# A decoder layer with two experts of eight a token: six batches grouped by expert in device memory, two left on all experts

## The chip, the cores and the metric

The kernel runs on one core of one Trainium2 chip, as one program without a loop in hardware: all steps are written out by Python. The metric is the device time of one execution in microseconds (us). TensorE (PE) multiplies, VectorE (DVE) and ScalarE (ACT) move results out of PSUM and work on them, GpSimd (POOL) does small element-wise work in SBUF, SyncE (SP) issues most transfers (DMA). Each engine takes its own instructions in order and waits on semaphores.

## What is computed

One layer on x, 8 batches of 112 tokens of width 256: linear attention with random features, cross attention to 375 context rows, and a mixture of eight experts of which each token uses two. After each comes the residual and a normalization.

```python
x = _layernorm(x + _L0_attn_ref(x, ...))                    # A: 16 heads, exp features
x = _layernorm(x + _L0_xattn_ref(x, ctx, ctx, mask, ...))   # B: softmax over 375 rows
logits = jnp.einsum('nh,eh->ne', xt, router_w)
scores, expert_idx = jax.lax.top_k(softmax(logits), 2)      # then scaled to sum 1
h = jnp.einsum('nh,ehd->end', xt, up_proj)                  # 8 experts, 256 -> 512
hidden = silu(h[..., :256]) * h[..., 256:]
out_e = jnp.einsum('end,edh->enh', hidden, down_proj)       # 256 -> 256
out = jnp.einsum('ne,enh->nh', gate, out_e)                 # gate is 0 but for two experts
x = _layernorm(x + out)
```

## The kernel before

One batch is one tile of 112 token rows. Its work is named by four letters. A is the first attention (`a_qk` to `a_pack`), a chain that goes through all engines. B is the second: sixteen score maxima on VectorE (`b_max`), their transposition (`b_shift`), twelve units of scores and exponentials (`b_unit`), and six groups of products with the values (`b_values`). T normalizes, projects, transposes x and makes the router's logits. C is the routing (`c_route1` to `c_route7`) and the experts: U is half of an up projection (`c_up`, L582), V and H make the hidden values (`hidden`, L947 and L955; `low`, L1049), D is a down projection (`c_down`, L600), and G adds its result times the gate, which is 0 for experts not chosen (`gated`, L935). All eight experts are computed for every batch.

A matmul of experts is done with three half-precision products (high and low part of either side), so an expert's up half is twelve matmuls of 128x112, and its down projection six of 112x256. The expert weights come in float32 and are split into two halves by ScalarE and VectorE (W, `w_split`, L753 and L978).

The order is written by hand in three texts, HEAD, MAIN (four times) and TAIL. Each engine takes the steps that it has, in the order of the text. Two batches are in flight, a third in its T or C steps: maxima of batch b stand beside A of batch b + 1, and the experts of earlier batches stand between all of them. The maxima and the units share two PSUM banks (`psc`), T uses the bank of the values (`ppv`). SyncE issues loads, and twelve transfers that spread the split keys of a batch over partitions (`spread_keys`), in the order of its own loop; a transfer that waits holds up all behind it.

Of the kernel before, what the change touches and what calls it, by code (L numbers as in the profile page):

```python
# [11 lines left out]
F32 = mybir.dt.float32  # L12
# [23 lines left out]

VALUE_PARTS = (KT * D, D)
TAIL_PARTS = (KT * D, D, KT * D, D, KT * E)
SMALL_PARTS = (2 * KT, 4 * M, 128, 2 + E + 1)

# [5 lines left out]
SPLITS = [f"split{e}" for e in range(E)]  # L46

# [6 lines left out]
    A.qk A.high A.v A.k_features A.q_features A.low A.kv A.read A.normalize W.0 A.turn A.output W.1 A.apply A.pack  # L54
    B.max0 B.max1 A.high A.low A.qk B.max2 B.max3 A.v B.max4 B.max5 B.max6 B.max7 B.max8 B.max9 B.max10 B.max11 W.2
    W.3 A.k_features B.max12 B.max13 A.q_features A.kv B.max14 B.max15 A.read B.shift A.normalize W.4 A.turn
    A.output W.5 B.unit0 B.unit1 B.unit2 B.unit3 B.unit4 A.apply B.values0 B.unit5 B.unit6 B.values1 B.values2
    B.unit7 B.unit8 B.unit9 A.pack W.6 B.values3 B.unit10 B.unit11 B.gather A.qk B.values4 B.values5 T.normalize
    B.max0 B.max1 A.v B.max2 B.max3 W.7 T.turn A.k_features B.max4 T.output B.max5 A.q_features B.max6 B.max7 A.kv
    T.apply B.max8 B.max9 T.turn_x A.high A.read B.max10 U B.max11 B.max12 U B.max13 A.normalize T.logits B.max14  # L60
    B.max15 U U A.turn B.shift C.route1 C.route2 V V A.low H A.output U C.route3 C.route4 V U B.unit0 B.unit1 U U
    B.unit2 A.apply B.unit3 C.route5 V C.route6 C.route7 V H U B.values0 B.values1 B.unit4 H B.unit5 U D B.unit6
    B.unit7 U B.unit8 G B.values2 B.values3 H B.unit9 A.pack U U G B.unit10 B.unit11 B.gather D B.values4 H
    B.values5 V B.max0 B.max1 D B.max2 T.normalize H B.max3 U B.max4 U T.turn A.qk B.max5 B.max6 A.high T.output A.v
    B.max7 B.max8 A.k_features G B.max9 B.max10 T.apply A.q_features B.max11 B.max12 D B.max13 T.turn_x A.kv B.max14
    B.max15 U A.read G B.shift V V A.normalize T.logits D H H A.turn C.route1 G A.low U G B.unit0 D A.output B.unit1
    B.unit2 D B.unit3 U G B.unit4 V B.values0 B.values1 B.unit5 U U C.route2 A.apply C.route3 G C.route4 C.route5
    B.unit6
"""
MAIN = """  # L70
    V B.unit7 D A.pack H H B.unit8 U U B.unit9 G V C.route6 B.values2 B.values3 C.route7 U U B.unit10 B.unit11 V D
    B.gather U B.max0 B.max1 A.qk G B.values4 B.values5 B.max2 H H A.v B.max3 A.high U B.max4 U B.max5 D T.normalize
    B.max6 B.max7 A.k_features B.max8 B.max9 T.turn U G B.max10 T.output B.max11 B.max12 V A.q_features A.kv V
    B.max13 T.apply U H B.max14 D U U B.max15 T.turn_x A.read H B.shift V G A.normalize U D A.turn G A.low G B.unit0
    V T.logits H B.unit1 D A.output B.unit2 B.unit3 D H U U D B.values0 B.values1 B.unit4 B.unit5 G G U A.apply U
    C.route1 C.route2 V C.route3 G C.route4 C.route5 B.unit6
"""
TAIL = """
    V B.unit7 H D A.pack U B.unit8 B.unit9 H G B.values2 B.values3 C.route6 U B.unit10 B.unit11 U U H H B.values4
    B.values5 C.route7 V B.gather V B.max0 B.max1 D G B.max2 U B.max3 T.normalize B.max4 B.max5 D T.turn B.max6  # L80
    B.max7 U G B.max8 B.max9 V T.output U H U B.max10 H B.max11 V D T.apply U G U B.max12 B.max13 U T.turn_x G D
    B.max14 B.max15 U T.logits D B.shift H U U B.unit0 D B.unit1 U V B.unit2 V G B.unit3 D B.values0 B.values1
    C.route1 H B.unit4 G G B.unit5 U C.route2 U V B.unit6 B.unit7 D V C.route3 C.route4 U U H H B.unit8 C.route5 U G
    C.route6 C.route7 B.values2 B.values3 B.unit9 H D B.unit10 B.unit11 B.gather V U G V G G B.values4 B.values5 H U
    D T.normalize U U T.turn D V V G H T.output G U D U T.apply H H U V D G T.turn_x U G D H V T.logits C.route1 G
    C.route2 D U U C.route3 C.route4 U C.route5 V H C.route6 D U U U G V D U H U V U G H D C.route7 G V H G V U G D
    U U G H D V V U G U D G H H V U U G D H G G D D
# [3 lines left out]
def steps_of(*texts):  # L91

    lists = {"U": UPS, "D": DOWNS, "V": HIDDEN, "G": GATED, "H": SPLITS}
    seen = {}
    for name in " ".join(texts).split():
        n = seen[name] = seen.get(name, -1) + 1
        if name in lists:
            yield "C", lists[name][n % len(lists[name])], n // len(lists[name])
        else:
            yield *name.split("."), n  # L100
# [36 lines left out]
def build(nc, x_both, ctx_cols, ctx_rows, mask, w_q, w_k, w_v, w_tail, w_experts, consts, out):  # L137
    with ExitStack() as ctx:
# [86 lines left out]
        ee = sb("ee", [T, 2])  # L225
        es = sb("es", [T, 1])
        er = sb("er", [T, 1])
        gg = sb("gg", [T, 2])
        g01 = sb("g01", [T, 2, E])
        gate = sb("gate", [T, 2, E])  # L230

# [905 lines left out]
```

## Time and profile before

| what | us |
|---|---|
| median of three runs | 339.49 |
| lowest and highest of them | 338.69, 341.0 |
| the profiled execution | 337.9 |
| span of its instructions | 336.1 |
| TensorE busy | 303.3 |
| VectorE busy | 241.4 |
| ScalarE busy | 184.7 |
| GpSimd busy | 101.2 |

The span runs from the first to the last instruction in the trace; what is left of the execution's time lies around it. A busy time is the union of an engine's instructions. Matmuls overlap, so the time of one in a list by form is longer than its share of the engine; in the chain of waits a piece is what it adds.

### The profile page before, as it was taken

How to read it: one execution, taken by the hardware profiler on the slowest of the kernel's cores; microseconds unless marked ns; L12 is line 12 of the kernel's file. 1: busy time of each engine (PE TensorE's matmuls, PEld its weight loads, DVE VectorE, ACT ScalarE, POOL GpSimd, SP SyncE). 2: the span in 40 equal slices, each digit the busy share in tenths (PEclk: the TensorE clock that was granted, in tenths of full speed). 3: DMA queues.
4: the chain of work that ended last, by engine and by line, in shares of the span. 5: the costliest groups of instructions: out<-in, count | busy, mean ns of one | idle time of the engine just before them, and what ended most of it. 6: DMA issues, size and time to landing. Idle time of an engine off the chain costs nothing.

```text
span 336.1 us, 10388 instructions
## 1 busy us (share of the span) xinstructions
PE 303.3 (90%) x4080; PEld 260.7 (78%) x4080; DVE 241.4 (72%) x621; ACT 184.7 (55%) x411; POOL 101.2 (30%) x173
## 2 busy tenths in 40 slices
PE   5463876899999999999999999999999999999992
PEld 4341644667988899889987999799979988899991
DVE  5526675498857877777878686867787799577863
ACT  2352547874775664655663675466556552573340
POOL 7222051214222322252224321523043233133331
PEclk9695698999999999999999999999999999999997
DMA  7688042740123021402140123002100210000000
GB/s 258 232 235 280 14 127 76 224 128 2 31 68 104 2 54 33 125 2 52 38 125 2 32 54 99 33 8 66 57 11 4 53 34 2 2 2 18 2 16 14
DMA packets 14210, 22.84 MB, mean 68 GB/s; under 512 B 2321, under 2 KB 10577, under 8 KB 14161
## 3 DMA queue, kind: packets, MB, share of 16 engines
q1 hardware_dynamic: 13138, 21.27, 21.3%
q10 hardware_dynamic: 1024, 0.92, 0.9%
q8 instruction: 32, 0.52, 0.7%
q14 instruction: 16, 0.13, 0.1%
HBM read 16.60 MB, written 0.92 MB: 52 GB/s over the span
## 4 chain that ended last, share of the span: by engine, by line
PE 81%; DVE 8%; issue 4%; ACT 3%; POOL 2%; DMA 1%; POOLq 0%; ACTq 0%; SPq 0%; DVEq 0%
PE pu L582 21%; PE pd L600 12%; PE ps L519 6%; PE ppv L507 6%; PE ps L487 5%; PE pa L390 5%; PE pa L410 4%; PE pa L417 3%; DVE mx L849 3%; PE pa L462 3%; PE pa L428 3%; PE pa L439 2%; PE ppv L546 2%; PE ps L496 2%; PE pa L399 2%
## 5 line engine op out<-in xcount | busy, mean ns | idle before, releaser
L849 DVE TENSOR_REDUCE mx<-ps 112x1 f32<-112x375 f32 x128 | 65.4, 540 | 16.2 <-PE ps L487 16.0
L1049 POOL TENSOR_TENSOR hd_l<-hd,hd_h 128x224 f16<-128x224 f32 x64 | 40.0, 629 | 108.6 <-ACT hd_h L738 104.8
L582 PE MATMUL pu<-x2h,wex_l 128*128 128x112 f16 x512 | 67.1, 213 | 0.4 <-DVE hd L955 0.4
L582 PE MATMUL pu<-x2h,wex_h 128*128 128x112 f16 x512 | 67.0, 213 | 0.0
L582 PE MATMUL pu<-x2l,wex_h 128*128 128x112 f16 x512 | 67.0, 213 | 0.0
L695 ACT ACTIVATE pr<-ps 125x448 f32<-125x448 f32 x96 | 48.6, 543 | 19.0 <-PE ps L519 16.0
L582 PEld LDWEIGHTS pu<-x2h,wex_l 128*128 128x128 f16 x512 | 41.4, 98 | 4.3 <-issue 1.6
L935 DVE SCALAR_TENSOR_TENSOR acc<-pd,gate,acc 112x256 f32<-112x256 f32 x56 | 26.9, 481 | 21.4 <-PE pd L600 21.1
L727 ACT ACTIVATE th<-pu 128x224 f32<-128x224 f32 x64 | 22.9, 357 | 33.6 <-PE pu L582 32.6
L487 PE MATMUL ps<-kp,qp 128*112 128x375 f16 x128 | 37.8, 342 | 2.7 <-ACT qp L679 1.2
L582 PEld LDWEIGHTS pu<-x2h,wex_h 128*128 128x128 f16 x512 | 37.6, 98 | 0.0
L582 PEld LDWEIGHTS pu<-x2l,wex_h 128*128 128x128 f16 x512 | 37.6, 98 | 0.0
L519 PE MATMUL ps<-qp,kp 128*125 128x224 f16 x192 | 30.7, 270 | 1.3 <-ACT pr L695 1.3
L738 ACT CAST hd_h<-hd 128x224 f16<-128x224 f32 x64 | 23.5, 378 | 12.0 <-DVE hd L955 10.7
L955 DVE SCALAR_TENSOR_TENSOR hd<-w,pu 128x224 f32<-128x224 f32 x64 | 24.8, 387 | 3.0 <-POOL hd_l L1049 0.9
L947 DVE SCALAR_TENSOR_TENSOR w<-th,pu 128x224 f32<-128x224 f32 x64 | 24.3, 380 | 3.6 <-ACT th L727 3.3
L600 PE MATMUL pd<-wex_h,hd_l 128*112 128x256 f16 x128 | 24.7, 274 | 2.1 <-DVE acc L935 1.0
L1015 POOL TENSOR_SCALAR kf<-kf 128x512 f32<-128x512 f32 x16 | 12.7, 796 | 42.3 <-ACT kf L646 42.2
L600 PE MATMUL pd<-wex_h,hd_h 128*112 128x256 f16 x128 | 24.4, 273 | 0.0
L600 PE MATMUL pd<-wex_l,hd_h 128*112 128x256 f16 x128 | 24.4, 273 | 0.0
L487 PEld LDWEIGHTS ps<-kp,qp 128*112 128x112 f16 x128 | 15.6, 131 | 11.3 <-DVE mx L849 6.1
L519 PEld LDWEIGHTS ps<-qp,kp 128*125 128x125 f16 x192 | 19.7, 139 | 5.7 <-ACT pr L695 2.6
(124 smaller groups left out, 585.2 us busy)
## 6 DMA issues: line engine op xcount, KB each, us to landing
wex<-in_w_experts SPq DMA_DIRECT2D x8, 768.0 KB, 5.5
vx<-in_ctx_rows SPq DMA_DIRECT2D x8, 408.0 KB, 3.2
kc<-in_ctx_cols SPq DMA_DIRECT2D x8, 375.0 KB, 4.3
kp<-kc_h SPq DMA_DIRECT2D x64, 46.9 KB, 2.0
x_both_in<-in_x_both SPq DMA_DIRECT2D x8, 240.0 KB, 3.6
kp<-kc_l SPq DMA_DIRECT2D x32, 46.9 KB, 2.4
out<-yo ACTq DMA_DIRECT2D x8, 112.0 KB, 1.9
tail_in<-in_w_tail SPq DMA_DIRECT2D x1, 776.0 KB, 7.2
```

The source lines that it names most:

```text
L487: nc.tensor.matmul(psc[h % 2][0:T, 0:S2], qp[:, p, h // 2, h % 2], kp[:, p, h // 2], start=True, stop=True).then_inc(max_mm.sem, 1)
L519: mm = nc.tensor.matmul(psc[u % 2][0:CH, n * 2 * T:(n + 1) * 2 * T], kp[:, p, 2 * q + n, c * CH:(c + 1) * CH], qp[:, p, 2 * q + n].rearran ...
L582: mm = nc.tensor.matmul(pu[e % 2][:, m * T:(m + 1) * T], ws[:, e, c:c + 128], xs[:, p, k], start=(n == 0), stop=(n == 3 * KT - 1))
L600: mm = nc.tensor.matmul(pd[0:T, 0:D], hs[:, e % NH, k * T:(k + 1) * T], ws[:, e, c:c + D], start=(n == 0), stop=(n == 5))
L695: nc.scalar.activation(pr[:, u % NP], psc[u % 2][0:CH, 0:4 * T], ACT.Exp, scale=1.0 / 16.0).then_inc(p_ready.sem, 1)
L727: nc.scalar.activation(th[:, e % 2], pu[e % 2][:, 0:2 * T], ACT.Tanh, scale=0.5 / WSCALE).then_inc(th_ready.sem, 1)
L738: nc.scalar.copy(hd_h[:, e % NH], hd[:, e % 2]).then_inc(hd_high.sem, 1)
L849: nc.vector.tensor_reduce(mx[:, h:h + 1], psc[h % 2][0:T, 0:S2], AX_X, ALU.max).then_inc(max_ready.sem, 1)
L935: nc.vector.scalar_tensor_tensor(out=acc[:, e % 2], in0=pd[0:T, 0:D], scalar=gate[:, p, e:e + 1], in1=prev, op0=ALU.mult, op1=ALU.add).the ...
L947: nc.vector.scalar_tensor_tensor(out=w1[:, e % 2], in0=th[:, e % 2], scalar=1.0, in1=pu[e % 2][:, 0:2 * T], op0=ALU.add, op1=ALU.mult).the ...
L955: nc.vector.scalar_tensor_tensor(out=hd[:, e % 2], in0=w1[:, e % 2], scalar=1.0 / WSCALE ** 2, in1=pu[e % 2][:, 2 * T:4 * T], op0=ALU.mult ...
L1049: nc.gpsimd.tensor_tensor(hd_l[:, e % NH], hd[:, e % 2], hd_h[:, e % NH], ALU.subtract).then_inc(hd_low.sem, 1)
```

## The change

Batches 0 to 5 no longer compute all experts. After routing, a matmul with a triangle of ones (`c_rank`) counts for each token how many earlier ones chose the same expert, and `c_place` makes from it a row number in a table in device memory, `grouped`, which has a region of 672 rows for each expert. `c_scatter` writes the token's row there twice, with two indirect transfers issued by GpSimd. When all six batches are there, `c_table` works out for 19 blocks of 112 rows which expert each belongs to and where it starts. SyncE reads the row from that table (`value_load`) and loads the block; TensorE reads the weights' offset (`pe.value_load` in `s_up`) and multiplies with weights addressed by it; the result goes back to the same rows. `s_gather` fetches the two results of each token, again with indirect transfers, `s_combine` and `s_finish` add, normalize and give them out. Regions are first filled with zeros (`fill`).

Batches 6 and 7 keep the steps U, V, H, D, G. The maxima of batches 0 to 6 use the banks `pu`, the T steps of batches 0 to 5 the bank `pd`. The low part of the keys (`a_low`) and of the packed queries move from VectorE to GpSimd. Expert weights are loaded and split over six batches instead of at the start. HEAD, MAIN and TAIL are written anew.

```diff
+SORTED = 6
+REGION = SORTED * T
+BLOCKS = (2 * SORTED * T + E * (T - 1)) // T
+EXPERT_LOADS = {1: (0, 1, 2), 2: (3,), 3: (4,), 4: (5,), 5: (6,), 6: (7,)}
+FILLS = {2: (0, 1), 3: (2, 3), 4: (4, 5), 5: (6, 7, 8)}
 MAIN = """
-    V B.unit7 D A.pack H H B.unit8 U U B.unit9 G V C.route6 B.values2 B.values3 C.route7 U U B.unit10 B.unit11 V D
...
+    B.values3 B.max0 B.max1 B.values4 C.route3 C.route4 C.route5 C.route6 C.route7 B.values5 B.max2 B.max3 A.qk
+    B.max4 C.rank B.max5 B.max6 C.place A.v B.max7 B.max8 W A.low A.k_features B.max9 B.max10 A.q_features B.max11
+    B.max12 T.normalize B.max13 A.kv B.max14 T.turn B.max15 A.read B.shift A.normalize T.output A.turn B.unit0
+    B.unit1 A.output B.unit2 B.unit3 T.apply B.values0 B.unit4 B.unit5 B.values1 B.unit6 A.apply B.unit7 T.turn_x
+    B.values2 B.unit8 B.unit9 A.pack B.unit10 T.logits B.unit11 C.route1 C.route2 B.gather A.high
 """
...
+        def max_banks(b):
+            return pu if b < B - 1 else psc
+        def tail_bank(b):
+            return pd if b < SORTED else ppv
...
+            def load_block(j, at):
+                if j == 0:
+                    sp.wait_ge(scattered, 2 * 16 * SORTED)
+                if j >= NX_S:
+                    sp.wait_ge(xst_mm.sem, xst_mm.at(j - NX_S))
+                sp.dma_start(xb[:, j % NX_S], grouped[bass.ds(at, T)]).then_inc(block_in[j % NX_S], 16)
+            def store_block(j, at):
+                sp.wait_ge(ys_ready.sem, ys_ready.at(j))
+                sp.dma_start(grouped[bass.ds(at, T)], ys[:, j % 2]).then_inc(block_out[j % 2], 16)
...
+            sp.wait_ge(table.sem, table.at(0))
+            rows, LAG = {}, 4
+            for j in range(BLOCKS + LAG):
+                if j < BLOCKS:
+                    rows[j] = sp.value_load(where[0:1, 0, j:j + 1], min_val=0, max_val=E * REGION + REGION - T)
+                    load_block(j, rows[j])
+                if j >= LAG:
+                    store_block(j - LAG, rows.pop(j - LAG))
...
+            def s_up(j, p):
+                where_weights[j] = pe.value_load(where[0:1, 1, j:j + 1], min_val=0, max_val=(E - 1) * EW)
+                pe.wait_ge(xsl_ready.sem, xsl_ready.at(j))
...
+                for ws, xs in ((wl_flat, xs_h), (wh_flat, xs_l), (wh_flat, xs_h)):
+                    for k in range(KT):
+                        mm = nc.tensor.matmul(pu[p][0:T, 0:2 * DE], xs[:, p, k], ws[:, bass.ds(weights(j) + k * 2 * DE, 2 * DE)],
+                                              start=(n == 0), stop=(n == 3 * KT - 1))
+                        n += 1
+                mm.then_inc(sup_mm.sem, 1)
...
+            def s_down(j, p):
+                pe.wait_ge(hsl_ready.sem, hsl_ready.at(j))
...
+                for hs, ws in ((hs_l, wh_flat), (hs_h, wl_flat), (hs_h, wh_flat)):
+                    for k in range(KT):
+                        mm = nc.tensor.matmul(pd[0:T, 0:D], hs[:, p, k], ws[:, bass.ds(weights(j) + KT * 2 * DE + k * D, D)],
+                                              start=(n == 0), stop=(n == 5))
...
+            def c_scatter(b, p):
+                pool.wait_ge(x2_ready.sem, x2_ready.at(b))
+                pool.wait_ge(place.sem, place.at(b))
+                if b == 0:
+                    pool.wait_ge(zeroed, 16 * (E + 1))
+                for n in range(2):
+                    nc.gpsimd.indirect_dma_start(grouped, bass.IndirectOffsetOnAxis(row[:, b, n:n + 1], 0), x2[:, b], None,
+                                                 ).then_inc(scattered, 16)
+            def s_gather(b, p):
+                if b == 0:
+                    for n in range(2):
+                        pool.wait_ge(block_out[n], 16 * ((BLOCKS + 1 - n) // 2))
+                pool.wait_ge(accs_ready.sem, accs_ready.back(b, 2))
+                for n in range(2):
+                    nc.gpsimd.indirect_dma_start(yg[:, p, n], None, grouped, bass.IndirectOffsetOnAxis(row[:, b, n:n + 1], 0),
+                                                 ).then_inc(gathered.sem[p], 16)
```

The last text, TAIL, places the steps so: the six scatters and the table beside maxima of batch 6 and attention A of batch 7; the 19 blocks (`S.turn_x`, `S.up`, `S.turn`, `S.down`) beside the units of batch 6 and all of B of batch 7; then U, V, H, D, G of batches 6 and 7 with the gathers and combines of batches 0 to 5.

## Rows read from the trace of the kernel before

**Rows 1.** The page, busy time: us, share of the span, instructions of each engine.

```profile
PE 303.3 (90%) x4080; PEld 260.7 (78%) x4080; DVE 241.4 (72%) x621; ACT 184.7 (55%) x411; POOL 101.2 (30%) x173
```

**Rows 2.** Busy time by stretches, cut at starts of A.qk: length, busy us, clock, DMA.

```profile
0.00:34.64 34.64, 17.29 (x100) 12.42 (x101) 16.52 (x21) 12.85 (x22) 13.27 (x20) 0.76 0.75 247
34.64:65.88 31.24, 24.37 (x218) 16.84 (x217) 20.34 (x34) 19.34 (x32) 8.13 (x8) 0.88 0.37 112
166.85:202.95 36.10, 35.94 (x513) 31.79 (x512) 27.51 (x77) 21.32 (x50) 10.79 (x20) 1.00 0.19 50
238.74:331.00 92.26, 89.73 (x1338) 80.87 (x1337) 69.84 (x200) 45.44 (x114) 27.81 (x51) 1.00 0.07 17
331.00:336.10 5.10, 0.09 (x1) 0.00 (x0) 1.51 (x4) 0.00 (x0) 0.74 (x2) 0.63 0.08 23
```

**Rows 3.** Chain of waits through one steady period: start us, us added, piece.

```profile
166.69 0.16 PE ps L487
168.62 0.89 PE ppv L507 x32
172.99 0.44 PE ppv L534 x4
176.74 0.86 PE ppv L546 x4
182.24 1.18 PE pu L582 x24
183.58 0.19 PE ppv L552 x2
184.71 0.95 PE ps L496 x16
186.83 0.66 PE pd L600 x6
187.68 0.20 PE ps L519 x2
187.88 0.37 PE ppv L563 x8
```

**Rows 4.** Timeline of the last experts and finish: start us, us, instruction, idle before.

```profile
328.28 0.38 DVE L947 SCALAR_TENSOR_TENSOR w<-th,pu 128x224 f32<-128x224 f32 x1
328.69 0.39 DVE L955 SCALAR_TENSOR_TENSOR hd<-w,pu 128x224 f32<-128x224 f32 x1
...
331.13 0.48 DVE L935 SCALAR_TENSOR_TENSOR acc<-pd,gate,acc 112x256 f32<-112x256 f32 x1 [1.26 <-PE pd L600]
331.65 0.43 DVE L773 BATCH_NORM_STATS2 stc<-acc 112x6 f32<-112x256 f32 x1
332.11 0.18 DVE L775 BATCH_NORM_AGGREGATE mvc<-stc 112x2 f32<-112x6 f32 x1
...
333.32 0.41 DVE L779 TENSOR_SCALAR yo<-acc,mvc,rsc 112x256 f32<-112x256 f32 x1 [1.02 <-POOL rsc L1010]
```

**Rows 5.** Groups by line and form: busy us, mean ns, idle before.

```profile
L849 DVE TENSOR_REDUCE mx<-ps 112x1 f32<-112x375 f32 x128 | 65.4, 540 | 16.2 <-PE ps L487 16.0
L978 DVE SCALAR_TENSOR_TENSOR wex_l<-wex,wex_h 128x1536 f16<-128x1536 f32 x8 | 13.9, 1748 | 3.6 <-ACT wex_h L753 3.5
L1036 POOL TENSOR_TENSOR x1b<-x,tail_in 128x256 f32<-128x256 f32 x8 | 5.8, 728 | 0.0
```

**Rows 6.** GpSimd beside weight splits (timeline), and its usual durations (by tile, by line).

```profile
45.12 3.51 POOL L1015 TENSOR_SCALAR kf<-kf 128x512 f32<-128x512 f32 x2 [14.75 <-ACT kf L646]
58.94 1.60 POOL L1008 TENSOR_SCALAR rsa<-mva 128x1 f32<-128x1 f32 x1 [7.53 <-DVE mva L775]
L1008 POOL TENSOR_SCALAR rsa<-mva x8: 190/190/1605, 28.1 to 263.4; 128x1 f32<-128x1 f32 x8
L1015 POOL TENSOR_SCALAR kf<-kf x16: 617/617/2812, 16.0 to 248.1; 128x512 f32<-128x512 f32 x16
```

**Rows 7.** Transfers: issue of one load (timeline); KB each, median us to landing.

```profile
57.54 0.37 SPq L323 DMA_DIRECT2D x_both_in<-in_x_both  x1
wex<-in_w_experts SPq DMA_DIRECT2D x8, 768.0 KB, 5.5
out<-yo ACTq DMA_DIRECT2D x8, 112.0 KB, 1.9
```

More of the change, by code:

```diff
@@ L46 @@
 SPLITS = [f"split{e}" for e in range(E)]
+WEIGHTS = [str(e) for e in range(E)]
 LOOPS = 4
 HEAD = """
[L54 to L67, printed above, removed]
@@ L68 @@
-    B.unit6
+    A.qk A.v A.high A.low A.k_features A.q_features A.kv A.read A.normalize A.turn A.output A.apply A.pack A.high
+    A.low B.max0 B.max1 W A.qk B.max2 B.max3 B.max4 B.max5 A.v B.max6 B.max7 W A.k_features B.max8 B.max9
+    A.q_features B.max10 B.max11 B.max12 B.max13 B.max14 B.max15 A.kv B.shift A.read A.normalize B.unit0 B.unit1
+    A.turn B.unit2 A.high A.low A.output B.unit3 B.unit4 A.apply B.values0 B.unit5 B.values1 B.unit6 B.unit7
+    B.values2 B.unit8 B.unit9 A.pack B.values3 B.values4 B.unit10 B.unit11 C.router B.gather B.max0 B.max1 A.qk
@@ new lines @@
+    B.max7 B.max8 A.low T.turn T.output B.max9 A.q_features B.max10 B.max11 C.scatter A.kv T.apply B.max12 B.max13
+    T.turn_x A.read B.max14 B.max15 T.logits A.normalize C.route1 C.route2 A.turn C.scatter B.shift C.route3
+    C.route4 C.route5 C.route6 C.route7 C.rank C.place C.table A.output W B.unit0 B.unit1 B.unit2 B.unit3 B.values0
+    B.values1 B.unit4 B.unit5 A.apply B.unit6 A.pack B.values2 B.unit7 S.turn_x B.values3 B.unit8 B.unit9 S.turn_x
+    S.up B.unit10 S.turn_x B.unit11 S.up S.turn B.gather B.max0 B.max1 B.values4 B.values5 S.turn_x S.turn S.down
@@ L356, in _ @@
             load_mask_row(0, 0)
-            for e in range(2):
-                sp.dma_start(wex[:, e % NX], w_experts[:, e]).then_inc(experts_in[e], 16)
             load_x(1, 1)
@@ L611, in _ @@
                 ("T", "output"): b_output, ("T", "turn_x"): b_turn_x, ("T", "logits"): b_logits,
+                ("C", "rank"): c_rank, ("S", "turn_x"): s_turn_x, ("S", "up"): s_up, ("S", "turn"): s_turn, ("S", "down"): s_down,
             } | {("B", f"max{h}"): b_max(h) for h in range(H)} | {("B", f"unit{u}"): b_unit(u) for u in range(QUADS * NC)}
@@ L997, in _ @@
                 ("C", "route5"): c_route5, ("C", "route6"): c_route6, ("C", "route7"): c_route7, ("C", "finish"): c_finish, ("C", "store"): c_store,
+                ("C", "place"): c_place, ("C", "router"): c_router, ("C", "table"): c_table, ("S", "turn_x"): s_turn_x, ("S", "up"): s_up, ("S", "turn"): s_turn,
+                ("S", "combine"): s_combine, ("S", "finish"): s_finish,
             } | {("W", str(e)): w_split(e) for e in range(E)}
```

424 lines of the change are left out of this document (340 added, 84 removed).

## The prediction

> **What bounds the kernel now.** I read the busy shares first: TensorE works 303.3 of 336.1 us, VectorE 241.4 [rows 1]. A share is an average, so I cut the span where A.qk of each batch starts [rows 2]. The reader is to see three stages there. Up to 34.64 us the first batch runs alone and TensorE is half idle. From 34.64 to 65.88 us the second batch enters; no expert matmul runs yet, and one batch takes 31.24 us with TensorE busy for 24.4. From there on experts fill every hole: in the period from 166.85 to 202.95 us TensorE is busy for 35.94 of 36.10 us. So the steady stage is bound by TensorE, and the chain of waits through it is nothing but TensorE pieces [rows 3]. In it one expert costs 1.18 us up and 0.66 us down, so eight experts take 14.7 us and the attention work of a batch the other 21.4.
>
> **What is removed.** Six batches lose their experts: 6 x 14.7 = 88 us of TensorE. In their place stand 19 blocks. In a block `s_up` has six matmuls of 512 columns; the six `pd` matmuls take 0.66 us for 256 columns each [rows 3], so twice that, 1.32 us; `s_down` costs 0.66, and two pairs of transposes 0.19 each: 2.36 us, or 44.8 for all. TensorE's bill falls by about 43 us. That would be the gain if TensorE stayed full. It can't: the blocks need the router's result of all six batches, since `load_block` waits for the sixth scatter, and so the holes of the attention stage, which experts fill today, stay empty. I therefore rebuild the span stage by stage.
>
> **Attention stage.** One period needs 21.4 us of TensorE. VectorE had 27.5 [rows 2], less eight times (0.38 + 0.39 + 0.48) for an expert and 1.0 for the finish [rows 4], leaves 16.5; keys and packing leave it for GpSimd (about 1.4), five small operations for the places (each like the 0.18 of [rows 4], about 1.0) and one weight split of 1.75 [rows 5] come: about 18. ScalarE is below both. None of these sets the period; the serial chain A.qk to A.pack does, through all engines, and the next batch's maxima wait for its end. The nearest measured period without experts is the 31.24 us of [rows 2]. It holds four splits (1.75 us each on VectorE) where the new order has one. Beside a split GpSimd's feature pass took 3.51 us for two, where one takes 0.62 at best, and its inverse root 1.60, where 0.19 is usual [rows 6]; three splits fewer give back about 3.7. The clock was 0.88 there, which is 3.7 us of lost TensorE time, of which I give back 2.5. The T steps of the previous batch come in (2.1 us of TensorE, about 3 with its routing on VectorE): plus 2.5. The maxima now use banks of their own, so they needn't wait for the exponentials; I count it in the T steps' favour. That makes 31.2 - 3.7 - 2.5 + 2.5 = 27.5. Bounds: 22 us below, if TensorE could be kept full; 31 above, the measured row as it is.
>
> The start: 34.6 now, less 1.0 for the split that no longer holds up the inverse root: 33.6. First period: 27.5 less the T steps (2.5), plus a second split (1.0) and the cold clock (2.5), 28.5; second, without a split, 26.5; four at 27.5. So A.qk of the last batch starts at 33.6 + 28.5 + 26.5 + 110 = 198.6 us, where it is 238.7 now [rows 2]: 40 us gained.
>
> **From there to the first block.** T of batch 5, its routing, rank and place, the scatter, and the table of 12 small dependent operations (about 0.2 us each, as those) come before a block can be loaded, beside attention A of the last batch. I take the rest of a period (24) and the table's 2.4: 26 us, to 224.6. The scatters are indirect transfers on GpSimd, which no row shows. Bounds for one issue: 0.37 us, the issue of a plain load, and 1.9 us, a small transfer until it has landed [rows 7]. Twelve scatters and twelve gathers are 4.4 to 46 us; GpSimd is busy 10.8 us of 36 [rows 2], so I take 1 us each and let them lie beside other work. If that cover is gone, k features of the last batch wait behind the early scatters. The fills (9 x 688 KB) and expert loads go through SP's queue between loads of later batches, and ahead of the next key spread; DMA was used to 19% in a steady period [rows 2], so I cost them nothing; uncovered, a fill is about the 5.5 us of an expert load [rows 7], and maxima wait.
>
> **Block stage.** TensorE: 44.8 for blocks; from batch 7 sixteen maxima of 0.16, the shift 0.95, twelve units of 0.20 and six value groups of 0.89: 11.2; the last four units of batch 6, 0.8 (its values fall ahead of the first block or beside its loading); T of batch 6, 0.44 + two pairs of 0.19 + 0.86 + 0.37 = 2.1 [rows 3]: 59 in all. New is a register load on TensorE's queue in every `s_up` (`pe.value_load`), and matmuls addressed by that register. No row shows one. Below: nothing, when earlier matmuls still fill the array; above: 1.9 us, a small transfer and back. The nearest row is a command of a queue, 0.37 us; I take 0.2, half of it, because while the maxima run VectorE is loaded as heavily as TensorE: 19 x 0.2 = 4. Together 63, to 287.6.
>
> **Dense stage.** Two batches with all experts are 29.4 us of TensorE and T of batch 7 another 2.1. VectorE has more: 16 x (0.38 + 0.39 + 0.48) = 20.0, two finishes of 1.0, six combines of two 0.48 operations, statistics 0.43 + 0.18 and an output of 0.41, 2.0 each = 12 [rows 4], T and routing about 5: 39 us. VectorE sets this stage, where TensorE does now. To 326.6, and the last chain from the last expert on is 5.1 us as now [rows 2]: 331.7 us of span. The run before was 337.9 us with a span of 336.1, so 1.8 lie around it: 333.5, rounded up to 334. After A.qk of the last batch the kernel now takes 97.4 us, and will take about 133: 36 of the 40 us are given back.
>
> **Rivals.** (a) *The attention stage packs to 24 us a batch.* For it: TensorE at 21.4 and the maxima's own banks. Against: the maxima alone are 16 x 0.5 us on VectorE [rows 5], and the chain through A is serial after them. Six periods at 3.5 less: 313. Chance 0.16.
>
> (b) *TensorE pays for the register loads in full: slower.* If each block waits 1 us instead of 0.2, 19 x 0.8 = 15 us more: 349; at 1.9 us 366. It decides for slower (over 343 us) from 0.7 us a block. For it: `s_up` stands behind short steps (0.19 or 0.66 us of array work) that cannot cover a longer load. Against: in a stage with waits for ScalarE and VectorE, a load may fall into one. Chance 0.26. The Trainium skill bears on this (DMA: Bandwidth & Descriptors, Latency and other measured facts): it gives a floor of about 600 ns for a tensor load. By that the loads would be an estimated 11 us instead of 4, and the sum 341; no row of this trace shows a load, and the sum above does not use it.
>
> (c) *GpSimd becomes the late one.* Scatters at 1.9 us ahead of the last batch's features, gathers ahead of the low parts of `hd`, and the two operations moved to it (the key split by the 0.73 us for 256 columns of [rows 5] about 2.1 us): +10, 344. Against: GpSimd's 30% share. Chance 0.10.
>
> (d) *The clock falls in the attention stage*, where TensorE is no longer full. For it: 0.76 and 0.88 in the two stages of [rows 2] that have no experts, with TensorE busy 50% and 78%. Against: 21.4 of 27.5 is 78% without a cold part, and the holes are short. One cold fifth of every period adds about 2 us: 346. Chance 0.08.
>
> The case summed above has the rest, 0.40, with a range of its own of 328 to 342.
>
> **How the numbers follow.** A measurement of this kernel tells about 1% from no change: under 336.1 is faster, over 342.9 slower. Of the likeliest case's 0.40, some 0.26 lie below 336, 0.12 within 1% and 0.02 above. With (a) faster comes to 0.43, with the shallow ends of (b) to (d) 0.45; same to 0.18; slower to 0.37. The range runs from a little above (a) to a little beyond the 1 us of (b): 316 to 354, which leaves out the deeper end of each.
>
> **What would show it.** Right: starts of A.qk 26 to 29 us apart with TensorE 75 to 80% busy between; first block near 225; about 3.3 us a block with everything beside it; VectorE the fuller engine in the last 40 us. Wrong: periods of 24 or 31; idle time of TensorE's weight load that is put to issue or its own sequencer in front of `s_up` (b); first block after 235, or `hd` low parts waiting behind gathers (c); a granted clock below 0.95 between 70 and 200 us (d).

## The result, and the profile after

The changed kernel takes 326.96 us, median of four runs (325.91 to 328.01), beside 340.25 us for the kernel before on the same chip: a ratio of 0.963, 95% interval 0.958 to 0.968. Forecast were 334 us, and a change of 1 to 2%; it is 3.7%. The profiled execution has a span of 324.8 us, 331.7 were summed.

Busy shares of the changed kernel, from its page (us, share of the span, instructions):

```profile
PE 278.3 (86%) x2958; PEld 208.5 (64%) x2958; DVE 217.7 (67%) x585; ACT 178.9 (55%) x392; POOL 117.5 (36%) x168
```

TensorE lost 25 us against [rows 1], not the 43 of the bill: a steady period keeps it busy for 23.2 us where 21.4 were taken, and the block stage for 63.7 where 59 were. The stretches, cut as in [rows 2] where A.qk of a batch starts and then at the first block, the first dense expert and the last chain (length, then busy us and count of PE, PEld, DVE, ACT, POOL, then clock, DMA share, GB/s):

```profile
0.00:33.50 33.50, 17.39 (x100) 12.39 (x101) 12.27 (x17) 9.99 (x20) 14.74 (x25) 0.78 0.63 215
33.50:59.80 26.30, 22.11 (x235) 15.91 (x235) 15.64 (x30) 17.38 (x31) 9.30 (x11) 0.96 0.17 47
59.80:85.80 26.00, 24.66 (x290) 17.36 (x289) 16.45 (x46) 16.73 (x38) 6.03 (x11) 1.00 0.56 148
109.90:134.00 24.10, 23.18 (x275) 17.01 (x274) 18.35 (x53) 17.75 (x36) 8.89 (x12) 1.00 0.55 159
182.20:210.74 28.54, 22.56 (x218) 15.81 (x217) 23.20 (x71) 16.94 (x32) 18.38 (x22) 0.93 0.31 88
210.74:277.23 66.49, 63.71 (x527) 47.14 (x528) 39.15 (x109) 34.07 (x97) 1.43 (x3) 0.95 0.20 59
277.23:319.70 42.47, 35.15 (x508) 31.86 (x505) 36.31 (x103) 12.85 (x38) 27.78 (x43) 1.00 0.20 56
319.70:324.80 5.10, 0.00 (x0) 0.00 (x0) 1.58 (x5) 0.00 (x0) 1.51 (x4) 0.78 0.16 48
```

The reader is to see where the forecast left the track: the fourth of these rows stands for four periods, each 24.1 us with TensorE busy for 23.2 of them, where 27.5 were summed.

| stage | forecast us | measured us |
|---|---|---|
| start | 33.6 | 33.5 |
| second, third period (the forecast's first, second) | 28.5, 26.5 | 26.3, 26.0 |
| four periods | 27.5 each | 24.1 each |
| A.qk of the last batch at | 198.6 | 182.2 |
| from there to the first block | 26 | 28.5 |
| block stage | 63 | 66.5 |
| dense stage | 39 | 42.5 |
| last chain | 5.1 | 5.1 |

So 16.4 us more than forecast were won in the attention stage (2.2 + 0.5 + 4 x 3.4 + 0.1 at the start), and 2.5 + 3.5 + 3.5 = 9.5 given back behind it; 331.7 - 16.4 + 9.5 = 324.8.

Two questions follow: why a period takes 24.1 us, and what sets each of the three stages behind it. In every experiment below, the kernel before ran beside the edited one, and ratios are to it; a total without an interval is that of a single run. The second period took 26.3 us at a clock of 0.96 in this profile and 29.3 at 0.80 in another of the same kernel, with the same instructions, so where an edit acts in one stage I read that stage, not the total.

### The profile page after: what moved, and what is told of

Same layout as the page of the kernel before. It is cut to its first block, busy times and chain, and to the rows that moved or that the text cites. A ratio compares the mean times of both kernels' runs of the same rounds, so it can differ in the third digit from the quotient of the medians.

```text
span 324.8 us, 8404 instructions
## 1 busy us (share of the span) xinstructions
PE 278.3 (86%) x2958; PEld 208.5 (64%) x2958; DVE 217.7 (67%) x585; ACT 178.9 (55%) x392; POOL 117.5 (36%) x168
## 4 chain that ended last, share of the span: by engine, by line
PE 44%; issue 21%; DVE 20%; POOL 9%; ACT 3%; DMA 1%; POOLq 0%; SPq 0%; DVEq 0%; ACTq 0%
DVE mx L1054 6%; PE pa L489 5%; PE ppv L611 4%; PE pu L588 4%; PE ps L624 4%; PE pu L719 3%; PE pa L561 2%; PE pa L509 2%; POOL grouped L1386 2%; DVE wex_l L1286 2%; PE pa L527 2%; PE pu L766 2%; PE pa L538 2%; PE pa L516 2%; PE pd L786 2%
## 5 line engine op out<-in xcount | busy, mean ns | idle before, releaser
L1054 DVE TENSOR_REDUCE mx<-pu 112x1 f32<-112x375 f32 x112 | 56.4, 540 | 7.4 <-PE pu L588 7.1
L588 PE MATMUL pu<-kp,qp 128*112 128x375 f16 x112 | 33.3, 346 | 6.7 <-DVE mx L1054 4.7
L1374 POOL TENSOR_TENSOR hd_l<-hd,hd_h 128x224 f16<-128x224 f32 x16 | 10.3, 654 | 44.8 <-ACT hd_h L925 44.5
L611 PE MATMUL ppv<-pr,vx 125*17 125x112 f32 x768 | 26.1, 264 | 0.0
L1346 POOL TENSOR_TENSOR kc_l<-kc,kc_h 128x750 f16<-128x750 f32 x8 | 12.5, 1558 | 33.5 <-ACT kc_h L826 33.4
L489 PE MATMUL pa<-x_both_in,wqk 128*128 128x112 f32 x128 | 18.4, 306 | 4.4 <-DMA wqk<-in_w_q 4.4
L489 PEld LDWEIGHTS pa<-x_both_in,wqk 128*128 128x128 f32 x128 | 18.2, 222 | 4.5 <-issue 4.4
L509 PE MATMUL pa<-small_in,qk 128*112 128x256 f32 x64 | 17.0, 414 | 4.1 <-ACT qk L818 4.1
L766 PE MATMUL pu<-x2h,wex_l 128*128 128x112 f16 x128 | 16.8, 213 | 0.8 <-DVE hd L1267 0.8
L766 PE MATMUL pu<-x2l,wex_h 128*128 128x112 f16 x128 | 16.8, 213 | 0.0
L766 PE MATMUL pu<-x2h,wex_h 128*128 128x112 f16 x128 | 16.7, 213 | 0.0
```

Source lines behind the costliest of these rows:

```text
L489: mm = nc.tensor.matmul(pa[0][:, (n * KT + c) * T:(n * KT + c + 1) * T], wqk[:, n, k, c * 128:c * 128 + 128], xc[:, p, k], start=(k == 0), ...
L509: mm = nc.tensor.matmul(pa[i][0:T, (t % 2) * 256:(t % 2) * 256 + 256], qk[:, 1, t], orf, start=True, stop=True)
L588: nc.tensor.matmul(max_banks(b)[h % 2][0:T, 0:S2], qp[:, p, h // 2, h % 2], kp[:, p, h // 2], start=True, stop=True).then_inc(max_mm.sem, 1)
L611: mm = nc.tensor.matmul(ppv[32 * j:32 * j + V1, q * T:(q + 1) * T], vx[0:CH, p, c, 4 * q + j], pr[:, u % NP, j * T:(j + 1) * T], start=(c ...
L766: mm = nc.tensor.matmul(pu[e % 2][:, m * T:(m + 1) * T], ws[:, e, c:c + 128], xs[:, at % 2, k], start=(n == 0), stop=(n == 3 * KT - 1))
L1054: nc.vector.tensor_reduce(mx[:, h:h + 1], max_banks(b)[h % 2][0:T, 0:S2], AX_X, ALU.max).then_inc(max_ready.sem, 1)
```

## Experiments on the attention periods

**The banks back.** One edit of the changed kernel:

```diff
         def max_banks(b):
-            return pu if b < B - 1 else psc
+            return psc
...
-                    if h < 2 and b < B - 1:
-                        pe.wait_ge(nmrow_ready.sem, nmrow_ready.back(b))
-                    elif h < 2:
+                    if h < 2:
                         pe.wait_ge(p_ready.sem, p_ready.back(b))
```

> One part undone: the score maxima and the steps that share their banks go back onto the two banks of the exponentials, and so wait for the exponentials of the batch before; all else as in the changed kernel. Theory A (the maxima's own banks are what packs the attention into 24 us): the steady periods go from 24.1 back to about 27, the first two from 26.2 to about 28, and the time to 343 to 347 us. Theory B (the order does it, the banks hardly matter): each period grows by at most 1 us, and the time is at most 333 us.

Measured: 332.5 us beside 336.47, ratio 0.988 (0.982 to 0.993); steady periods of 25.2 us. The waits of TensorE in one of them (us in all, times, longest):

```profile
PE ps L586 <- ACT pr L880: 1.1, 1, 1.1
PE ps L586 <- DVE mx L1052: 0.7, 1, 0.7
```

The first line is the bank: a maximum's matmul waits 1.1 us for an exponential of the batch before. The second stands in the changed kernel too. So the banks give 1.1 us a period: theory A, that they are what packs the stage, falls, and theory B is met but for 0.1 us.

**The kernel before with one expert a batch.**

```diff
-DOWNS = [f"down{e}" for e in range(E)]
+EX = 1
+DOWNS = [f"down{e}" for e in range(EX)]
...
+KEEP = {"U": (16, (0, 1)), "D": (8, (0,)), "V": (8, (0,)), "G": (9, (7, 8)), "H": (8, (0,))}
```

> The kernel before with one expert for each batch in place of eight (leaves out seven of the eight experts' share of the output); its banks, its splits and the order of its steps stay. Nothing but attention, router and one expert is left in a period. Theory A (shared banks hold attention to about 27 us): steady periods of 27 to 29 us. Theory B (the row of 31.2 us that I started from carried loose order, split and a slow clock; attention packs wherever TensorE is free): steady periods of 24 to 25.5 us.

Measured: 292.53 us; last periods of 29.5 and 29.6 us at full clock, with no split in them (the two before them, cut where A.qk stands elsewhere in the order, have 33.4 and 25.9, 29.65 on average):

```profile
155.10:184.60 29.50, 25.30 (x301) 18.91 (x300) 19.78 (x55) 16.94 (x36) 6.62 (x13) 1.00 0.22 61
```

Less its one expert, 1.84 us of TensorE [rows 3], if that counts in full, this is about 27.7 us: what I had summed. Both theories missed: attention does not pack anywhere TensorE is free, and 1.1 us of banks don't explain 27.7 against 24.1. Of what else differs, T's bank, the work moved to GpSimd and the order of the steps, the next run puts back the order alone.

**The old order.** The steps of the four steady periods of the changed kernel stand as in the kernel before, all the rest as in the changed one:

```diff
 MAIN = """
...
-    B.max4 C.rank B.max5 B.max6 C.place A.v B.max7 B.max8 W A.low A.k_features B.max9 B.max10 A.q_features B.max11
-    B.max12 T.normalize B.max13 A.kv B.max14 T.turn B.max15 A.read B.shift A.normalize T.output A.turn B.unit0
-    B.unit1 A.output B.unit2 B.unit3 T.apply B.values0 B.unit4 B.unit5 B.values1 B.unit6 A.apply B.unit7 T.turn_x
-    B.values2 B.unit8 B.unit9 A.pack B.unit10 T.logits B.unit11 C.route1 C.route2 B.gather A.high
...
+    C.rank B.max4 B.max5 C.place T.normalize B.max6 B.max7 W A.low A.k_features B.max8 B.max9 T.turn B.max10 T.output
+    B.max11 B.max12 A.q_features A.kv B.max13 T.apply B.max14 B.max15 T.turn_x A.read B.shift A.normalize A.turn
+    B.unit0 T.logits B.unit1 A.output B.unit2 B.unit3 B.values0 B.values1 B.unit4 B.unit5 A.apply C.route1 C.route2
+    B.unit6 B.unit7 A.pack B.unit8 B.unit9 B.values2 B.unit10 B.unit11 B.gather A.high
```

> The changed kernel with the attention steps of its four steady periods in the order of the kernel before; banks, splits, steps for the places as in the changed kernel. Theory (the new order is what keeps TensorE filled; the banks give 1.1 us of a period more, as the run with shared banks showed): the four periods go from 24.1 to between 26 and 27.5 us and the run gets 8 to 13 us longer. Rival (any order packs once the maxima have banks of their own): at most 24.8 us a period, 3 us in all.

Measured: 351.35 us, periods of 29.6 us: 5.5 us more each, twice what I expected, although the banks are their own. One period, TensorE's waits in it, and the end of the serial chain (chain of waits: start us, us added, piece):

```profile
117.50:147.10 29.60, 24.03 (x274) 17.07 (x274) 18.39 (x52) 17.83 (x36) 8.85 (x12) 1.00 0.44 130
```

```profile
PE pu L588 <- DVE mx L1054: 2.3, 3, 1.3
PE ps L624 <- ACT pr L882: 1.1, 2, 0.6
PE pa L553 <- DVE an L1019: 0.8, 1, 0.8
PE pd L642 <- DVE row_of L1149: 0.8, 1, 0.8
PE pa L571 <- POOL qs L1355: 0.3, 1, 0.3
```

```profile
139.45 0.44 DVE ra L1027
...
140.91 0.55 POOL rsa L1321
142.45 0.68 POOL qs L1355
143.18 0.57 PE pa L571 x8
```

From A.output on, 139.45, to A.pack, 143.18, the chain runs through VectorE and GpSimd. The same engines, the same busy times within 1 us, and 5.6 us in which TensorE has nothing. Only part of them lie at this end of the chain: 0.3 at A.pack and 1.1 at exponentials that nothing covers. The largest wait, 2.3 us, is for maxima, which VectorE shares here with the T steps; 0.8 more goes to T's first matmuls, whose bank `pd` the places are read from, and 0.8 to A.turn. In the changed kernel the only such wait of a period is 0.7 us, for a maximum, and its chain looks otherwise:

```profile
111.87 0.62 DVE qk L1001
112.49 0.91 DVE mx L1054 x2
115.88 1.66 DVE wex_l L1286
119.48 1.04 PE pa L527 x32
125.31 1.12 PE pa L561 x4
129.32 0.51 PE ppv L611 x16
130.41 0.42 PE pa L571 x8
132.81 0.89 PE ppv L611 x32
```

From 118.5 us on it is, but for 0.35 us of ScalarE, TensorE's own work, piece after piece; between A.output (L561) and A.pack (L571) stand exponentials, values and T steps of two batches, and the serial chain lies behind them. Only the stretch up to 118.47 us, with maxima, places and the split, hangs on VectorE.

**Which part of the order.** Only the T steps go back among the maxima (two value and routing steps shift with them):

```diff
-    B.max12 T.normalize B.max13 A.kv B.max14 T.turn B.max15 A.read B.shift A.normalize T.output A.turn B.unit0
...
+    B.max4 C.rank B.max5 B.max6 C.place A.v B.max7 T.normalize B.max8 W A.low A.k_features T.turn B.max9 T.output
+    B.max10 A.q_features B.max11 B.max12 T.apply B.max13 A.kv B.max14 T.turn_x B.max15 A.read B.shift A.normalize
+    A.turn T.logits B.unit0 B.unit1 A.output B.unit2 B.unit3 B.values0 B.unit4 B.unit5 B.values1 B.unit6 A.apply
```

> The changed kernel with one part of the old order in its four steady periods: the output steps T of the batch before run among the maxima, not among the exponentials. If they are what fills TensorE while the batch's own serial chain runs: periods of 27 to 29.5 us, most of the 5.5 us that the whole old order cost. If the fill comes from the exponentials and their values instead: at most 25 us.

Measured: 337.79 us, periods of 26.7 us, 2.6 more than 24.1: between the two expectations. TensorE's waits are 3.1 us in such a period, 1.2 of them for maxima and the rest at A.turn, T.output and the shift. The T steps' place is about half of the order's 5.5 us; the rest lies in the other steps that stand elsewhere (exponentials, values, A.apply, the places), of which none was tried by itself.

**The split aside.** VectorE's split (1.66 us on the chain above) moves behind B.shift, with a letter L of its own:

```diff
-    B.max12 T.normalize B.max13 A.kv B.max14 T.turn B.max15 A.read B.shift A.normalize T.output A.turn B.unit0
+    B.max12 T.normalize B.max13 A.kv B.max14 T.turn B.max15 A.read B.shift L A.normalize T.output A.turn B.unit0
...
-            } | {("W", str(e)): w_split(e) for e in range(E)}
+            } | {("L", str(e)): w_split(e) for e in range(E)}
```

> VectorE's half of the splitting of an expert's weights (1.66 to 1.75 us, two-input) is moved from the middle of the score maxima to a place behind them, where VectorE waits for TensorE. If the split on the maxima costs its whole length, as the chain of waits shows it: each period from the second on falls by 1.0 to 1.7 us, 319 to 322 us in all. If it only shifts a wait that another step then has: at most 2 us in all, 325 to 327.

Measured: ratio 0.968 (0.962 to 0.975), steady periods of 23.9 us: 0.2 less, not 1.7. The chain shows why:

```profile
116.07 0.86 PE pa L498 x4
117.25 1.73 PE pa L509 x8
119.30 1.50 PE pa L516 x4
```

Where the split stood, TensorE's own A.v, k and q features now stand on the chain; they had been hidden beside it. A piece of 1.66 us on the chain was worth 0.2, because TensorE had 22.9 us of work in 23.8 (the same stretch) waiting behind. The total does not show it: this run's second period was 29.3 us, in the stretch with the uneven clock.

**The keys' low part back on VectorE.**

```diff
+            def a_low(b, p):
+                dve.wait_ge(kp_high.sem, kp_high.at(b))
...
+                nc.vector.tensor_tensor(kc_l[:].rearrange("p k s -> p (k s)"), kc[:, p].rearrange("p k s -> p (k s)"),
+                                        kc_h[:].rearrange("p k s -> p (k s)"), ALU.subtract).then_inc(kp_low.sem, 1)
```

> One part undone: the low part of the keys is again subtracted on VectorE (about 0.9 us there), not on GpSimd (1.56 us). If VectorE's time is what sets the period: +0.9 us in each of 8 periods, 332 to 335 us. If VectorE's idle stretches swallow it: 326 to 329 us. If GpSimd is what is late (the part beside the splits takes 2.6 us there): up to 4 us faster, 323.

Measured: 329.64 us, ratio 0.979 (0.973 to 0.984), between the first two expectations; periods of 24.9 us, 0.8 more. In the chain of waits it stands with its 0.85 us next to the split, ahead of the maxima that feed TensorE, so VectorE is the later one in that part of a period and there it counts in full. Taking 1.66 us out of the same place gave only 0.2, since TensorE's own work lies right behind; adding to it has no such cover. The edit that moved this operation to GpSimd was worth close to the 0.9 us a period expected here.

## Experiments on the blocks

**Register loads taken away, and doubled.**

```diff
-                where_weights[j] = pe.value_load(where[0:1, 1, j:j + 1], min_val=0, max_val=(E - 1) * EW)
+                where_weights[j] = j * E // BLOCKS * EW
```

> TensorE takes the weights of each block at a fixed place in place of one loaded into a register; the 19 loads on TensorE's queue are gone (leaves out the right choice of expert in the blocks). If TensorE pays for the loads: 19 times 0.25 to 0.38 us, 5 to 7 us faster than the changed kernel, ratio to before 0.942 to 0.948. If the loads lie in waits that are there anyway: less than 1.5 us, ratio 0.959 to 0.963.

```diff
+                pe.value_load(where[0:1, 1, j:j + 1], min_val=0, max_val=(E - 1) * EW)
                 where_weights[j] = pe.value_load(where[0:1, 1, j:j + 1], min_val=0, max_val=(E - 1) * EW)
```

> The register load of each block is done twice. If TensorE pays for them: 5 to 12 us slower than the changed kernel, ratio to before 0.978 to 0.998. If they are covered: within 1.5 us, ratio 0.963 to 0.967.

Measured: without loads 323.31 us, ratio 0.953 (0.947 to 0.959), block stage 62.7 us; doubled 336.77, ratio 0.996 (0.992 to 0.999), block stage 73.6. The time without loads lies between its two expectations, the doubled one in the first of its own. The stage of the changed kernel was 66.5 in one profile and 64.9 in another, so a first load costs 0.1 to 0.2 us a block, a second 0.4 or a little more. The two profiles differ by the clock, 0.95 and 0.98; length times clock, an estimate of the stage at full clock, is 63.2 and 63.6 us, beside 59.6 without loads and 72.1 doubled: 0.2 for the first load, about 0.45 for the second. TensorE's weight loads ahead of the up matmuls waited, in the changed kernel:

```profile
PEld pu L719 <- issue: 6.8, 18, 0.6
```

and with the loads doubled:

```profile
PEld pu L720 <- issue: 14.7, 18, 1.3
```

That is 0.38 us each, 0.6 at the longest, of which about half is covered by matmuls still in the array. The Trainium skill (DMA: Bandwidth & Descriptors, Latency and other measured facts) gives about 600 ns as the floor of a tensor load; the longest wait here agrees, but the price of a first load on TensorE was a third of it or less.

**Loads a block ahead.**

```diff
                 mm.then_inc(sup_mm.sem, 1)
+                if j + 1 < BLOCKS:
+                    load_weights(j + 1)
```

> The register load of a block stands behind the up matmuls of the block before, not ahead of its own. If TensorE's queue runs ahead of its array while 1.3 us of matmuls stand in it: the 3.8 us that the fixed weights gave back are gained, block stage 66.5 to between 62.5 and 64 us. If the load holds the queue wherever it stands: no change, 66 to 67.

Measured: 321.77 us beside 338.63, ratio 0.956 (0.951 to 0.962); block stage 61.4 us. The waits shrink to

```profile
PEld pu L722 <- issue: 1.0, 4, 0.3
```

TensorE's queue does run ahead of its array: with 1.3 us of matmuls ahead of it, the load is paid by nobody. At a clock of 0.97 the stage is 59.5 us by the same estimate, as without loads; the 61.4, less than was expected, owes the rest to the clock.

## Experiments on the last period and the dense stage

**One split from the last period to the third.**

```diff
-    A.k_features B.max12 B.max13 A.q_features B.max14 B.max15 A.kv B.shift A.read T.turn B.unit0 B.unit1 A.normalize
+    W A.k_features B.max12 B.max13 A.q_features B.max14 B.max15 A.kv B.shift A.read T.turn B.unit0 B.unit1 A.normalize
...
-    C.route4 C.route5 C.route6 C.route7 C.rank C.place C.table A.output W B.unit0 B.unit1 B.unit2 B.unit3 B.values0
+    C.route4 C.route5 C.route6 C.route7 C.rank C.place C.table A.output B.unit0 B.unit1 B.unit2 B.unit3 B.values0
```

> The second weight split of the last attention period goes to the third period, which has none. If that split delays the last batch, as the chain of waits shows it (1.60 us of a GpSimd inverse root beside it, 0.19 otherwise): last A.qk to first block 28.5 to between 26 and 27 us, third period 26.0 to between 26 and 27, together 0.5 to 2.5 us faster. If another step takes its place: no change within 0.7 us.

Measured: ratio 0.966 (0.960 to 0.973), which tells nothing by itself; last A.qk to first block 27.5 us (28.5 before), third period 26.4 (26.0). The inverse root of A of the last batch, in the changed kernel beside the split (timeline):

```profile
204.86 1.60 POOL L1319 TENSOR_SCALAR rsa<-mva 128x1 f32<-128x1 f32 x1 [0.51 <-DVE mva L990]
```

and with the split gone:

```profile
208.56 0.19 POOL L1319 TENSOR_SCALAR rsa<-mva 128x1 f32<-128x1 f32 x1 [0.50 <-DVE mva L990]
```

1.41 us of the chain are gone, as [rows 6] has it, and 1.0 of it reaches the first block, half a microsecond short of the 26 to 27 expected; 0.4 comes back in the third period.

**Finish on ScalarE, gathers later, and both.** The normalizing of the grouped batches goes to ScalarE; then the gather issues go behind the inverse root of the batch before; then both.

```diff
-                normalized(b, accs[:, p], mvs, rss, rss_ready, yos[:, p], yos_ready)
+                nc.scalar.activation(yos[:, p], accs[:, p], ACT.Identity, bias=rss[0:T, 3:4],
+                                     scale=rss[0:T, 1:2]).then_inc(yos_ready.sem, 1)
```

> The last step of the six grouped batches (normalizing 112x256, 0.43 us each on VectorE) goes to ScalarE, with two more tiny operations of 0.2 us each on GpSimd. If VectorE sets the dense stage, as forecast: 6 times 0.43, 2 to 3 us faster than the changed kernel, ratio to before 0.953 to 0.957. If the stage is set by GpSimd's inverse roots and gathers, or by TensorE: no change, or 1 us slower.

```diff
-    T.normalize V V C.route7 S.gather U U H T.turn S.gather D G U T.output H V G S.combine U T.apply V D S.finish
-    S.gather U U U U H T.turn_x D G H U D S.combine G T.logits C.route1 V C.route2 U S.gather H G H C.route3 V
...
+    T.normalize V V C.route7 S.gather U U H T.turn D G U T.output H V G S.combine S.gather U T.apply V D S.finish U U U U H
+    T.turn_x D G H U D S.combine S.gather G T.logits C.route1 V C.route2 U H G H C.route3 V C.route4 D S.finish G D
...
```

> Only the place of GpSimd's gather issues changes: the gathers of a batch are issued right behind the inverse root of the batch before, not two batches' worth at once ahead of it. If GpSimd's queue is what holds the first half of the dense stage (two gathers, 2.2 us of issue with their pauses, stand ahead of two inverse roots there): the dense stage goes from 41.3 to 38.5 to 39.5 us, 2 to 3 us faster than the changed kernel. If VectorE's total sets the stage: unchanged within 0.5 us.

> As the run with later gathers, and the normalizing of the six grouped batches on ScalarE as in the run before. In that run ScalarE stood 4.7 us behind GpSimd's late factors, with the tanh of the experts queued behind it. If that wait was the whole loss: dense stage 37 to 39 us, 1 to 2.5 us less than with later gathers alone. If ScalarE's order stays a bottleneck: 40 us or more.

Measured, from the first dense up matmul to the start of the last two down matmuls (a little less than the stage of the table): 41.3 us in the changed kernel; 44.5 with the finish on ScalarE (330.39 us, ratio 0.974, 0.966 to 0.981); 51.1 with later gathers (335.04, 0.990, 0.986 to 0.994); 53.7 with both (340.04, 1.006, 1.001 to 1.011). All three are losses; of all that was expected, only the second case of the run with both covers what came. With the finish on ScalarE (timeline; in brackets the idle time before and who ended it):

```profile
293.13 0.60 ACT L952 ACTIVATE wex<-wex,rss 112x256 f32<-112x256 f32 x1 [4.73 <-POOL rss L1407]
293.63 0.58 ACT L914 ACTIVATE th<-pu 128x224 f32<-128x224 f32 x2
```

ScalarE stands for 4.73 us at an operation that no one is in a hurry for, and the tanh of two experts stand behind it. With later gathers (chain of waits):

```profile
291.52 0.98 POOL wex L1395
292.81 2.65 DMA wex<-grouped,row
295.49 0.50 DVE wex L1223
298.29 0.98 POOL wex L1395
```

Here one batch's round, from gather through transfer, combine and inverse root to the next gather, is 6.8 us (291.52 to 298.29), and VectorE stands 2.93 us at the first of these combines for the landing. What I took for a hindrance, two batches' gathers at once, is what hides these rounds.

The waits are not the whole loss. TensorE, which stands 2.01 us with the finish on ScalarE and 3.18 with later gathers, then runs at the lower clock level (1.2 GHz) for a while: the granted clock of the stage is 0.92, 0.85 and, with both, 0.86, where it is 1.00 in the changed kernel. On the chain of waits of the run with the finish on ScalarE stand

```profile
298.32 1.51 PE pd L786 x6
301.99 2.57 PE pu L766 x36
```

where the changed kernel has, for the same matmuls,

```profile
302.13 1.78 PE pu L766 x36
315.05 0.85 PE pd L786 x6
```

With a second down projection of 1.50 that is 2.1 us of the 3.2 lost; with later gathers five such pieces make an estimated 3.4 of the 9.8.

**One VectorE operation less.**

```diff
-                nc.vector.scalar_tensor_tensor(out=yg[:, p, 0], in0=yg[:, p, 0], scalar=gg[:, b, 0:1], in1=x2[:, b],
...
-                nc.vector.scalar_tensor_tensor(out=accs[:, p], in0=yg[:, p, 1], scalar=gg[:, b, 1:2], in1=yg[:, p, 0],
+                nc.vector.scalar_tensor_tensor(out=accs[:, p], in0=yg[:, p, 1], scalar=gg[:, b, 1:2], in1=x2[:, b],
```

> One of the two VectorE operations in which a grouped batch's two expert outputs are combined is left out (0.52 to 0.55 us, six times; leaves out the share of each token's first expert). If VectorE's total sets the dense stage: 41.3 falls to between 38 and 39 us. If the stage hangs on the chain through GpSimd's gathers and inverse roots: 40.3 us or more.

Measured: 325.35 us; first up to last down 39.4 us (41.3), and behind it 5.5 us (6.3): 2.7 us for 6 x 0.55 = 3.3 of VectorE. The stage lies between the two expectations, nearer to the first. So VectorE's total seems to set most of the stage, as the prediction had it; but the operation also stands between gather and inverse root, and this run alone does not part the two. The attempts above failed by what they made late.

**Joined.** Loads a block ahead, the split from the last to the third period, and in the four steady periods the split behind B.shift; beside it the changed kernel again.

> Three edits together: register loads a block ahead (5.1 us of the block stage in its own run), the last period's second split in the third period (1 us and 1.4 us), in the four steady periods VectorE's split behind the maxima (0.2 us each). If they add up: 6 to 8 us faster than the changed kernel, ratio to before 0.938 to 0.945. If they overlap, since each only uncovers the next wait: no faster than the loads alone, 0.948 to 0.957.

> The changed kernel itself, on the chip and beside the runs of the joined version: the ratio of the first comparison again, 0.958 to 0.968.

Measured: 321.26 us (319.92 to 322.33) beside 328.07 for the changed kernel and 338.47 for the kernel before: ratio 0.951 (0.947 to 0.955), against 0.970 (0.965 to 0.974). It is 6.8 us faster than the changed kernel beside it, which itself missed its expected 0.958 to 0.968. By the difference the edits add up; by the ratio, and with the loads alone at 321.77 us, they do not. The totals don't decide it, but all parts are seen in their stages: 61.4 us of blocks (64.9 in the changed kernel beside it), four periods of 23.9 (24.1), 27.5 to the first block (28.5), third period 26.4 (26.0). That adds to 3.5 + 0.8 + 1.0 - 0.4 = 4.9 us. The two profiled executions are 8.0 us apart; the other 3.1 are in the second period, 26.3 and 29.3 us long at a clock of 0.96 and 0.80, which the changed kernel shows by itself too. So of the 6.8 between the medians 4.9 are shown to be the edits'.

## Why the prediction was wrong

**The attention stage: the term of 27.5 us.** This is the step that failed. The sentence "none of these sets the period; the serial chain A.qk to A.pack does" was drawn from a row of the kernel before, 34.64 to 65.88 us in [rows 2], and so from its order of steps. For that order the sum was fair, if anything low: 27.7 and 29.6 us in the two runs that keep it. But the change rewrites the order, and I priced that at nothing. It is worth 5.5 us a period, the banks 1.1, which I also set to nothing "in the T steps' favour". The T steps, which I added as 2.5 us of load, are filler as well: spread from the last maxima to A.pack they fill waits of the chain, and their place alone is worth 2.6. With both, TensorE is busy for 23.2 of 24.1 us and sets the period, which I gave as rival (a), at 24 us and 0.16. The argument against it, that the chain through A is serial after the maxima, holds for either order; but in the new one other batches' work keeps TensorE busy meanwhile. Nor was the chain's end the largest loss of the old order: 2.3 of its 5.3 us of waits are for maxima.

**What was right there.** The start (33.6; 33.5), and for its reason: the first inverse root took 1.60 us before and 0.19 after. The third period (26.5; 26.0) was luck: it was worked out from the same 27.5, and TensorE is busy for 24.66 of its 26.00 us. The second period's 28.5 lies between the 26.3 and 29.3 seen. GpSimd's slow operations beside a split held. The split's price of 1.0 us a period did not: 0.2 where TensorE is full. The fills and expert loads were hidden, with DMA at 0.55 where it was 0.19: the last of the four periods, at 0.41, is as long as the others. A fill took 9.5 us to land (median), not 5.5.

**To the first block: 26; 28.5.** The twelve scatter issues took about 0.94 us each, as taken (1 us), with pauses of 0.30 between them. I left out that this stretch holds a second split, worth 1.0 here. And the cover that I counted on was partly gone: six issues stand back to back in GpSimd's queue, and the features and the keys' low part follow on the chain (timeline):

```profile
187.59 0.94 POOL L1386 DMA_INDIRECT grouped<-x,row  x1 [0.30 <-issue]
188.60 2.09 POOL L1326 TENSOR_SCALAR kf<-kf 128x512 f32<-128x512 f32 x2
190.77 1.51 POOL L1346 TENSOR_TENSOR kc_l<-kc,kc_h 128x750 f16<-128x750 f32 x1
193.29 1.21 POOL L1332 TENSOR_SCALAR qf<-qf 128x448 f32<-128x448 f32 x2
```

A.read, which needs the last of these, starts 12.4 us after A.qk here and 11.3 in a steady period, about 1.1 us that no run tried to take away: a part of rival (c). The clock of 0.93 is not the reason: the same stretch took 28.55 us at 0.99 with the split aside and 28.62 at 0.86 with fixed weights.

**Block stage: 63; 66.5.** The register loads, rival (b), came out as taken: 0.2 us a block where 0.2 was chosen, not the 0.7 that would have decided. The matmuls too: six of 512 columns added 1.29 us behind running matmuls, and took 1.50 where TensorE had stood for the load, where 1.32 was summed. What I missed is the clock after a stretch in which TensorE waits; it had stood 2.74 us, to 208.83, for the last batch's packing (chain of waits of the changed kernel):

```profile
213.54 2.75 PE pu L719 x6
217.16 1.29 PE pu L719 x6
221.73 1.50 PE pu L719 x6
```

The first group ran at the lower level (1.2 GHz); the whole stage has 0.95, about 66.5 x 0.05 = 3.3 us, an estimate that holds the difference. In the other profile of the same kernel the stage has 0.98 and 64.9 us.

**Dense stage: 39; 42.5.** VectorE is the fuller engine, 36.3 us where 39 were summed, and taking from it shortens the stage. But a busy sum is a floor, not a time: 6.2 us of idle time came to it. At the stage's start, from 281.58 to 291.12 us, the chain of waits runs through GpSimd's queue, part of rival (c) (timeline):

```profile
286.99 0.18 DVE L990 BATCH_NORM_AGGREGATE mvb<-stb 112x2 f32<-112x6 f32 x1
287.23 0.94 POOL L1395 DMA_INDIRECT wex<-grouped,row  x1 [0.30 <-issue]
288.24 0.48 POOL L1319 TENSOR_SCALAR rsb<-mvb 128x1 f32<-128x1 f32 x1
290.29 0.19 POOL L1319 TENSOR_SCALAR rss<-mvs 128x1 f32<-128x1 f32 x1
```

The inverse root `rsb` is issued at 288.24, while its input was ready at 287.17 (286.99 + 0.18), and `rss` behind it. What that delay is worth stays open: the run with later gathers was to show it and made another chain late. Rival (d), a falling clock, did not come in the steady periods (1.00), but in the block stage (0.95).

The errors partly cancelled: with the attention stage as it came out, 16.4 us shorter, the rest of the sum would have given 317, and the three stages behind it were 9.5 us too short.

## What to carry to other kernels

Before anchoring a stage on a row of the old trace, ask whether the change keeps the order that made that row; if it rewrites the order, the floor is the fullest engine's own work, and the row tells only what the old order reached. A wait on the chain is worth what stands behind it: look at how full the next engine is before pricing its removal. And work of another batch placed inside a serial chain is a cover rather than a load, as long as the engine that does it is not full; the same goes for transfers issued two batches ahead. A wait that empties TensorE can cost twice: here the clock fell behind it, and the next matmuls paid too.

## What the hardware showed that I had not expected

- A register load on TensorE's queue held the next weight load by 0.38 us on the mean when it stood right ahead of it, about 0.2 us a block in the end, and cost nothing when it stood behind 1.3 us of matmuls: the queue ran ahead of the array.
- An indirect transfer of 112 rows of 1 KB held GpSimd for 0.94 to 0.98 us and landed about 2.6 us later, as the gathers of the chain above show. Issued two batches ahead the landing was hidden, but the holding time delayed an inverse root on the same queue by 1.1 us.
- The granted clock of the second attention period was 0.96 in one run of the changed kernel and 0.80 in another, and that period 26.3 and 29.3 us long.
